# Eight key-weight tiles loaded before the second token block, and a block's squares divided between two engines

**Profile.** How to read it: one execution, slowest core, us unless ns; L and a number is a source line. 1 busy time by engine, 2 the same in 40 slices (tenths; PEclk the granted TensorE clock), 3 DMA queues, 4 the chain that set the end, 5 groups by cost and what they waited for, 6 DMA issues and landing times.

```text
span 3013.3 us, 46594 instructions; the slowest of 8 cores (2995.8 to 3013.3 us)
## 1 busy us (share of the span) xinstructions
PE 2897.4 (96%) x18744; PEld 1801.4 (60%) x18744; DVE 1275.0 (42%) x1531; ACT 621.2 (21%) x1007; POOL 280.5 (9%) x445
## 2 busy tenths in 40 slices
PE   6899999999999999999999999999999999999983
PEld 2368445854444444444444444488888888888731
DVE  3497433251863333333333334455322234222387
ACT  2223100122760011111111111122111111111176
POOL 1000000000000001111111000000011111111000
PEclk9999999999999999999999999999999999999997
DMA  9784924462684469998788657767877887788889
GB/s 160 117 167 78 166 32 69 113 112 84 210 238 85 84 104 149 153 151 151 146 146 150 123 105 149 150 147 175 170 144 131 144 222 162 128 137 179 254 181 212
DMA packets 98514, 435.29 MB, mean 144 GB/s; under 512 B 10112, under 2 KB 10496, under 8 KB 81152
## 3 DMA queue, kind: packets, MB, share of 16 engines
q0 software_dynamic: 69648, 304.18, 59.4%
q1 hardware_dynamic: 28656, 128.14, 12.8%
HBM read 572.86 MB, written 125.83 MB: 232 GB/s over the span
## 4 chain that ended last, share of the span: by engine, by line
PE 84%; DMA 7%; DVE 4%; issue 2%; ACT 1%; DVEq 1%; POOL 0%; SPq 0%; ACTq 0%; POOLq 0%
PE psp L982 31%; PE psp L993 27%; PE psp L683 6%; PE psp L692 4%; PE psp L781 3%; PE psp L775 3%; PE psp L986 3%; DMA out<-xs 3%; PE psp L896 2%; PE psp L874 2%; DMA ud<-Wd 1%; PE psp L739 1%; DMA xc<-xb 1%; DMA ud<-wd_d 1%; DVEq L1676 1%
## 5 line engine op out<-in xcount | busy, mean ns | idle before, releaser
L982 PE MATMUL psp<-hid,un 128*128 128x512 bf16 x2496 | 553.9, 380 | 0.0
L982 PEld LDWEIGHTS psp<-hid,un 128*128 128x128 bf16 x2496 | 244.7, 98 | 296.0 <-issue 3.0
L982 PE MATMUL psp<-h_t,un 128*128 128x512 bf16 x1872 | 416.8, 379 | 1.8 <-ACT tA L1904 1.8
L993 PE MATMUL psp<-ud,d_B 128*128 128x256 bf16 x3584 | 396.8, 273 | 0.0
L993 PEld LDWEIGHTS psp<-ud,d_B 128*128 128x128 bf16 x3584 | 350.7, 98 | 40.6
L982 PEld LDWEIGHTS psp<-h_t,un 128*128 128x128 bf16 x1872 | 183.1, 98 | 222.9 <-issue 2.2
L993 PE MATMUL psp<-ud,d_T 128*128 128x256 bf16 x2688 | 300.3, 273 | 6.4 <-DVE d_T L1553 3.4
L993 PEld LDWEIGHTS psp<-ud,d_T 128*128 128x128 bf16 x2688 | 263.5, 98 | 38.7 <-issue 7.4
L683 PE MATMUL psp<-xc,w 128*128 128x512 bf16 x896 | 198.1, 383 | 8.3 <-DVE xc L1162 8.3
L1921 ACT ACTIVATE tB<-psp 128x512 f32<-128x512 f32 x79 | 47.2, 597 | 667.4 <-PE psp L982 351.1
L1488 DVE TENSOR_TENSOR tA<-psp,tA 128x512 f32<-128x512 f32 x64 | 44.3, 692 | 328.4 <-ACT tA L1935 263.8
(11 more groups left out here) (242 smaller groups left out, 3084.1 us busy)
## 6 DMA issues: line engine op xcount, KB each, us to landing
un<-Wup POOLq DMA_DIRECT2D x128, 512.0 KB, 8.1
ud<-Wd POOLq DMA_DIRECT2D x48, 896.0 KB, 15.4
un<-Wf POOLq DMA_DIRECT2D x60, 512.0 KB, 8.1
pa_d<-st POOLq DMA_DIRECT2D x60, 512.0 KB, 18.7
xc<-xb POOLq DMA_DIRECT2D x16, 1024.0 KB, 50.1
xs<-xn SPq DMA_DIRECT2D x8, 2048.0 KB, 10.9
out<-xs SPq DMA_DIRECT2D x8, 2048.0 KB, 16.2
h_d<-hst SPq DMA_DIRECT2D x64, 256.0 KB, 8.6
```

The costliest lines, as they stand in the source:

```text
L982: mm = t.matmul(psp[:, bank], w[:, 128 * c:128 * c + 128], x[:, c], start=(fresh and c == 0), stop=(c == 15), skip_group_check=True)
L993: mm = t.matmul(psp[:, bank, 256 * jj:256 * jj + 256], x[:, c, tok:tok + 128], w[:, 256 * c:256 * c + 256], start=(fresh and c == 0 and jj ...
```

**Old kernel.**

| | before |
|---|---|
| measured, median of 3 | 3015.65 us |
| profiled execution | 3014.8 us |
| its span, slowest core | 3013.3 us |
| TensorE matmul busy | 2897.4 us (96%) |
| VectorE busy | 1275.0 us (42%) |
| ScalarE busy | 621.2 us (21%) |

**Computes.**

```python
def _layernorm(x, axis=-1, eps=1e-5):
    m = jnp.mean(x, axis=axis, keepdims=True)
    v = jnp.var(x, axis=axis, keepdims=True)
    return (x - m) / jnp.sqrt(v + eps)

def _L0_attn_ref(x, Wqkv, bqkv, Wo, bo):
    ...
    qkv = jnp.einsum('bsc,cf->bsf', x, Wqkv) + bqkv
    qkv = qkv.reshape(B, S, 3, d)
    q, k, v = (qkv[:, :, 0], qkv[:, :, 1], qkv[:, :, 2])
    scale = 1.0 / jnp.sqrt(jnp.float32(d)).astype(x.dtype)
    attn = jnp.einsum('bqd,bkd->bqk', q, k) * scale
    attn = jax.nn.softmax(attn, axis=-1)
    out = jnp.einsum('bqk,bkd->bqd', attn, v)
    return jnp.einsum('bqd,dc->bqc', out, Wo) + bo

x = x + _layernorm(_L0_attn_ref(_layernorm(x, axis=-1), ...), axis=-1)
x = x + _layernorm(_L0_ffn_ref(_layernorm(x, axis=-1), ...), axis=-1)
```

**Patch.** All eight key tiles are loaded ahead of block 3: five into `w1`, three into new buffers `kx` that lie where block 1 is loaded later. Block 2 takes all eight key groups, 0 and 1 of them woven piece by piece, before block 3, and the statistics of block 3 begin between the halves of group 7. Block 3 then takes groups 5, 6, 7, 0 woven, and 1 to 4. In the statistics of blocks 2 and 3 the squares of even pairs of slices are ScalarE's into `sq[0]`, those of odd pairs VectorE's into `sq[1]`, and the sum of a pair of slices is followed at once by that of its squares. The value tiles' loads are placed anew around the load of block 1, and VectorE's sums for block 0 stand at other places among the evictions.

```diff
--- before.py
+++ after.py
@@ -26,10 +26,11 @@
 XORD = (2, 3, 0, 1)
 
 
+KX3 = (5, 6, 7, 0, 1, 2, 3, 4)
+
+
 def o_koth(dc, b):
-    if dc < 4:
-        return 4 * (b - 2) + dc
-    return 2 * dc + (b - 2)
+    return dc if b == 2 else 8 + KX3.index(dc)
 
 
 def o_voth(j, b, tc):
@@ -271,6 +272,7 @@
+    kx = [at(f"kx{n}", [128, 4096], BF16, (176 + 8 * n) * KB) for n in range(3)]

@@ -377,11 +379,12 @@
-    x_ld = [sem(f"x_ld{b}") for b in range(4)]
+    x_ld = [sem(f"x_ld{b}") for b in range(2)]
+    kx_ld, sq_dve = sem("kx_ld"), sem("sq_dve")

@@ -417,6 +420,9 @@
 
     sq_add, own_sum, own_mm = (sem(n) for n in ("sq_add", "own_sum", "own_mm"))
 
+    def k_tile(dc):
+        return w1[dc] if dc < 5 else kx[dc - 5]
+
     def tokens(tc):
         return slice((tc % 4) * 128, (tc % 4) * 128 + 128)
 
@@ -459,37 +465,40 @@
         def load_x(b, p):
             return g.dma_start(xc[b][:, 8 * p:8 * p + 8], xb[b, :, 8 * p:8 * p + 8])
 
-        def load_w1(n):
-            if n >= 5:
-                m = n - 5
-                last = o_koth(m, 3) if m < 8 else o_voth((m - 8) // 2, 3, 3)
-                g.wait_ge(qkv_mm, last + 1)
-            src = Wk[n].rearrange("p a b -> p (a b)") if n < 8 else Wv[n - 8].rearrange("p a b -> p (a b)")
-            g.dma_start(w1[n % 5][:], src).then_inc(w1_ld[n % 5], 16)
+        def load_k(n):
+            ld = w1_ld[n] if n < 5 else kx_ld
+            g.dma_start(k_tile(n)[:], Wk[n].rearrange("p a b -> p (a b)")).then_inc(ld, 16)
+
+        def load_v(n):
+            if n < 5:
+                g.wait_ge(qkv_mm, o_koth(n, 3) + 1)
+            else:
+                g.wait_ge(qkv_mm, o_voth((n - 5) // 2, 3, 3) + 1)
+            g.dma_start(w1[n % 5][:], Wv[n].rearrange("p a b -> p (a b)")).then_inc(w1_ld[n % 5], 16)
 
         for p in range(4):
             load_x(2, p).then_inc(x2_ld[p], 16)
         g.dma_start(gw[:], Wg[:]).then_inc(s_gw, 16)
-        for n in range(4):
-            load_w1(n)
+        for n in range(8):
+            load_k(n)
         for p in range(4):
             load_x(3, p).then_inc(x3_ld[p], 16)
-        load_w1(4)
         for p in range(4):
             load_x(0, p).then_inc(x_ld[0], 16)
-        for n in range(5, 10):
-            load_w1(n)
-        for p in range(4):
+        load_v(0)
+        load_x(1, 0).then_inc(x_ld[1], 16)
+        load_v(1)
+        for p in range(1, 4):
             load_x(1, p).then_inc(x_ld[1], 16)
-        for n in range(10, 16):
-            load_w1(n)
+        for n in range(2, 8):
+            load_v(n)
+
         def load_q(n):
             if n < 4:
-                m = (11, 12, 13, 15)[n]
-                g.wait_ge(qkv_mm, o_voth((m - 8) // 2, 3, 3) + 1)
+                g.wait_ge(qkv_mm, o_voth((3, 5, 6, 7)[n] // 2, 3, 3) + 1)
             else:
                 g.wait_ge(qkv_mm, o_q(n - 4, 1) + 1)
-            s = (1, 2, 3, 0)[n % 4]
+            s = (3, 0, 1, 2)[n % 4]
             g.dma_start(w1[s][:], Wq[n].rearrange("p a b -> p (a b)")).then_inc(w1_ld[s], 16)
 
         def load_own(k, role):
@@ -693,23 +702,37 @@
                               w[:, 256 * cc:256 * cc + 256], start=(c == 0), stop=(c == 31))
             mm.then_inc(qkv_mm, 1)
 
-        def stats(bi, b):
-            if bi > 0:
-                t.wait_ge(st_var, bi)
-            if bi > 1:
-                t.wait_ge(x_ld[b], 64)
-            for p in range(4):
-                if bi < 2:
-                    t.wait_ge((x2_ld if bi == 0 else x3_ld)[p], 16)
-                for c in range(8 * p, 8 * p + 8):
+        def stats(bi, b, es):
+            for e in es:
+                if e == 0 and bi > 0:
+                    t.wait_ge(st_var, bi)
+                if e % 4 == 0:
+                    t.wait_ge((x2_ld if bi == 0 else x3_ld)[e // 4], 16)
+                for c in (2 * e, 2 * e + 1):
                     mm = t.matmul(psp[:, 0], onb[:], xc[b][:, c], start=(c == 0), stop=(c == 31))
-                if p == 3:
+                if e == 15:
                     mm.then_inc(st_sum, 1)
-                for e in range(4 * p, 4 * p + 4):
-                    t.wait_ge(sq_rdy, 16 * bi + e + 1)
-                    t.matmul(psp[:, 1], onb[:], sq[e % 2][:, 0], start=(e == 0), stop=False)
-                    t.matmul(psp[:, 1], onb[:], sq[e % 2][:, 1], start=False,
-                             stop=(e == 15)).then_inc(sq_use, 1)
+                t.wait_ge(sq_dve if e % 2 else sq_rdy, 8 * bi + e // 2 + 1)
+                t.matmul(psp[:, 1], onb[:], sq[e % 2][:, 0], start=(e == 0), stop=False)
+                t.matmul(psp[:, 1], onb[:], sq[e % 2][:, 1], start=False, stop=(e == 15)).then_inc(sq_use, 1)
+
+        def k_pieces(dcs, b, n_rdy):
+            banks = [bank_of(o_koth(dc, b)) for dc in dcs]
+            for p in range(8):
+                t.wait_ge(xc_rdy, n_rdy + p + 1)
+                for dc, bank in zip(dcs, banks):
+                    for c in range(4 * p, 4 * p + 4):
+                        mm = t.matmul(psp[:, bank], k_tile(dc)[:, 128 * c:128 * c + 128], xc[b][:, c],
+                                      start=(c == 0), stop=(c == 31))
+                    if p == 7:
+                        mm.then_inc(qkv_mm, 1)
+
+        def k_half(dc, b, bank, half):
+            for c in range(16 * half, 16 * half + 16):
+                mm = t.matmul(psp[:, bank], k_tile(dc)[:, 128 * c:128 * c + 128], xc[b][:, c],
+                              start=(c == 0), stop=(c == 31))
+            if half == 1:
+                mm.then_inc(qkv_mm, 1)
 
         def own_stats(bi):
             t.wait_ge(st_var, bi)
@@ -726,39 +749,40 @@
             mm.then_inc(rc_mm, 1)
 
         t.wait_ge(s_one, 16)
-        stats(0, 2)
-        for dc in range(4):
+        stats(0, 2, range(16))
+        for dc in range(2):
             t.wait_ge(w1_ld[dc], 16)
-            kq_group(o_koth(dc, 2), w1[dc], xc[2], 0 if dc == 0 else None)
-        stats(1, 3)
-        banks = [bank_of(o_koth(dc, 3)) for dc in range(4)]
-        for p in range(8):
-            t.wait_ge(xc_rdy, 8 + p + 1)
-            for dc in range(4):
-                for c in range(4 * p, 4 * p + 4):
-                    mm = t.matmul(psp[:, banks[dc]], w1[dc][:, 128 * c:128 * c + 128], xc[3][:, c],
-                                  start=(c == 0), stop=(c == 31))
-                if p == 7:
-                    mm.then_inc(qkv_mm, 1)
+        k_pieces((0, 1), 2, 0)
+        for dc in range(2, 7):
+            if dc < 5:
+                t.wait_ge(w1_ld[dc], 16)
+            else:
+                t.wait_ge(kx_ld, 48)
+            kq_group(o_koth(dc, 2), k_tile(dc), xc[2])
+        stats(1, 3, (0, 1))
+        bank = bank_of(o_koth(7, 2))
+        k_half(7, 2, bank, 0)
+        stats(1, 3, (2, 3))
+        k_half(7, 2, bank, 1)
+        stats(1, 3, range(4, 16))
+        k_pieces(KX3[:4], 3, 8)
         t.wait_ge(s_cst, 64)
-        for dc in range(4, 8):
-            t.wait_ge(w1_ld[dc % 5], 16 * (dc // 5 + 1))
-            kq_group(o_koth(dc, 2), w1[dc % 5], xc[2])
-            kq_group(o_koth(dc, 3), w1[dc % 5], xc[3])
+        for dc in KX3[4:]:
+            kq_group(o_koth(dc, 3), k_tile(dc), xc[3])
         r_columns((2, 3), 2)
         t.wait_ge(s_cst, 64)
         for j in range(4):
-            n0, n1 = 8 + 2 * j, 9 + 2 * j
-            t.wait_ge(w1_ld[n0 % 5], 16 * (n0 // 5 + 1))
-            t.wait_ge(w1_ld[n1 % 5], 16 * (n1 // 5 + 1))
+            n0, n1 = 2 * j, 2 * j + 1
+            t.wait_ge(w1_ld[n0 % 5], 16 * (n0 // 5 + 2))
+            t.wait_ge(w1_ld[n1 % 5], 16 * (n1 // 5 + 2))
             for b in (2, 3):
                 for tc in range(4):
                     v_group(o_voth(j, b, tc), w1[n0 % 5], w1[n1 % 5], xc[b], tc)
                 if b == 2 and j in (0, 3):
                     own_stats(2 if j == 0 else 3)
         for dc in range(8):
-            s = (1, 2, 3, 0)[dc % 4]
-            loads1 = 4 if s == 0 else 3
+            s = (3, 0, 1, 2)[dc % 4]
+            loads1 = 2 if s == 3 else 3
             t.wait_ge(w1_ld[s], 16 * (loads1 + dc // 4 + 1))
             for b in (0, 1):
                 kq_group(o_q(dc, b), w1[s], xc[b], (2 + b) if dc == 0 else None)
@@ -1146,6 +1170,14 @@
 
 
     def dve(v):
+        def square(bi, b, e):
+            if e % 4 in (0, 1):
+                v.wait_ge((x2_ld if bi == 0 else x3_ld)[e // 4], 16)
+            if 16 * bi + e >= 2:
+                v.wait_ge(sq_use, 16 * bi + e - 1)
+            x = xc[b][:, 2 * e:2 * e + 2]
+            v.tensor_mul(sq[1][:], x, x).then_inc(sq_dve, 1)
+
         def stats(bi, b):
             v.wait_ge(st_sum, bi + 1)
             if bi > 0:
@@ -1174,7 +1206,7 @@
-                v.wait_ge(sq_rdy, 32 + 16 * b + k + 1)
+                v.wait_ge(sq_rdy, 16 + 16 * b + k + 1)

@@ -1281,25 +1313,28 @@
             v.wait_ge(u_mm, own_done(k, 4))
             v.tensor_mul(Kn[:, 2 * k + 1, 0:512], psp[:, chain_bank(k, 0)], r_rep[0][:]).then_inc(c21, 1)
 
+        for e in range(1, 16, 2):
```

(43 more changed lines are left out.)

**Effect.** New time over old: 1.0042, so close to no change.

Over 18 executions of each kernel, run in turn, the changed kernel takes 1.0042 times as long as the one before, with a 95% interval of 1.0022 to 1.0062. (Executions in which a whole die ran at a lower mean clock, with either kernel and down to 0.81, are left out of this and every other comparison, which leaves 12 of each kernel here.) These 12 fall into two groups: four at 3013.75 to 3016.89 us, and eight at 3031.79 to 3042.24 us. The kernel before has eleven at 3014.51 to 3021.71 us and one at 3038.16 us. The forecast of 3012 us, within 0.2%, was wrong: the kernel was slower.

What follows compares the result with a forecast made beforehand. TensorE was taken to bound the kernel from block 3's centering onward; statistics ending at 119.5 us plus 67.5 put the value groups at 187 us against 189.9, a 3 us gain, giving 3012 us, range 3006.5 to 3016.5.

Steps and rivals of the forecast that it cites:

- the sum: Time to block 3's statistics' end plus what must follow: values start at T+67.5, or 187 us, against 189.9; gain 3 us.
- The front: Stretch up to the end of block 3's statistics: loads, key groups and squares, put at 119.5 us, against 99.2 before.
- The 9 us that the forecast saw cut from the front: Before the value groups: 9 us cut from the front, most of it lost to the reduction.
- The counterweight: Before block 3's first eviction: mean, centering, reciprocal and 14.14 us reduction make VectorE set the pace; TensorE stalls some 3 us.
- It should reach the end: After the value groups: later loads and own blocks' sums have slack, so the 3 us gain should last.
- The case for slower: VectorE's squares and backlog delay block 0's sums and column factors; value groups wait for evictions: about 3022 us; slower, chance 0.06.

**Why the forecast of 3012 us was wrong.**

**The main cause of the measured slowdown was in no term of the sum.** The forecast took 3 us off the start of the value groups and said that this should reach the end; it had no term for a lower clock in the matmuls behind it. That is the step that failed. The comparison that counts came out at 1.0042 (1.0022 to 1.0062) because in 8 of the 12 compared executions a pair of neighbouring cores ran for a time under a third granted clock. In the profiled one it was 0.81 on cores 2 and 3 from 164.5 us on, for 161 us, while TensorE was busy without a break: 768 value matmuls took 100.83 us there and 83.84 us on a core at the full clock. The later of the two started the feed-forward part 27.6 us behind that core and ended 27.0 us behind the latest of the other six. In the seven executions without a profile the low clock is read from the mean clock of the late pair, 0.975 to 0.979. The four executions without it took 3013.75 to 3016.89 us, the eight with it 3031.79 to 3042.24 us. What is argued and not shown is that the change brings this on. The kernel before had at most one such execution among 12, run in turn with these, which speaks for it. Three later sets of the changed kernel, on three chips, had none in 26 compared executions, and the kernel before once had a lower clock for a short part of a run too (mean clocks of 0.978 and 0.977 on one pair, 0.967 and 0.969 on the next). What sets it off stays open. The Trainium skill, "TensorE: Matmul & The Clock Gate", section "What's actually happening", tells of a peak-current limiter that takes a whole die to 13/16 of the 2.4 GHz clock when a third core of it begins dense matmuls, and holds it while the load lasts. The level agrees, 0.81; the extent does not, for cores 0 and 1 of the same die stayed at 1.00 under the same matmuls, and cores 2 and 3 were back at 1.00 from 330 to 350 us with TensorE still busy for all 20 us.

**The front came out right, in part by luck.** I put the centering of block 3 at 119.5 + 1.6 = 121.1 us; on core 7, one of the six at the full clock, it began at 120.98. Three terms made that: the two woven groups of block 2 waiting for the second weight tile (put at 46 us, their first matmul came at 45.94), five groups at 6.9 us, and twelve shared pairs of squares at 2.1 us for two, which took 1.9. Two errors cancelled: the statistics ended at 118.6 us, 0.9 us ahead of the forecast, and the three short VectorE operations behind them took 2.4 us, not 1.6. The 9 us that the forecast saw cut from the front do not follow from its own terms either: four more groups are 27.7 us, the statistics were to end 119.5 - 99.2 = 20.3 us later, and the rest is 7.4 us.

**The counterweight was right in kind and nearly in size.** The forecast said that VectorE would set the pace after this, since the reduction for block 0 now stands ahead of the four evictions, and put the first eviction's end at 157.1 us, 37.6 us behind the end of the statistics; the groups restarted at 156.96 us, 38.4 us behind it. It said that TensorE would stall some 3 us; it stalled 2.9 us on that core, which kept the full clock afterwards, and 4.1 us on core 2. A kernel in which 20 unread matmuls kept the clock up ahead of the woven groups confirms it: they took 27.80 in place of 30.61 us, and the eviction came at 155.68 us all the same.

**One local term was missed: the restart.** I priced the stall by its length and let the four groups behind it run at 27.7 us. They took 29.20, as TensorE came back at the lower of its two clock levels. With the stall filled by 16 unread matmuls the clock stayed up and they took 27.79 us, against 29.47 us unfilled; over the profiles of the changed kernel and of its variants with the stall, that core took 29.2 to 30.6 us, so a restart costs 1.4 to 2.9 us. The value groups so started at 188.03 us, not 187, and the local gain on that core was 1.9 us, not 3. One core says little here: in the profile before, the eight cores start them at 188.2 to 191.5 us, 189.5 in the mean, and the means of the changed kernel are 188.1 us (the six cores at the full clock), and 188.5, 189.7 and 188.5 us in three later profiles.

**"It should reach the end" holds only in part.** In three later sets, without the 0.81 clock, the changed kernel measured 0.9993 (0.9983 to 1.0003), 0.9997 (0.9987 to 1.0007) and 0.9996 (0.9987 to 1.0006) of the kernel before: 1 to 2 us in 3020, and each interval holds 1. The filled stall, which gives back another 1.6 to 2.1 us at the value groups (mean of eight cores), measured 0.9993, 0.9996 and 0.9998, no better. A part of that is shown to be spent again: TensorE waits some 3 us before the softmax products in every kernel, and in the three profiles with the stall filled the clock fell behind that wait on 12 of 24 cores, which then took 124.1 to 124.3 us from the attention scores to the output projection. The other 12, and all 56 cores of seven profiles of kernels without the filled stall, took 122.3 to 122.7 us. The rest is not traced. A gain of 2 us at 188 us is below the scatter of what comes later: within the profile before alone, the cores began the up projection between 902.0 and 911.4 us, though their value groups began within 3.3 us of each other.

**The case for slower named the wrong mechanism.** It was about 3022 us through a backlog of VectorE that holds up the evictions of the value groups. That did not come: on a core at the full clock TensorE goes from key groups to columns to value groups without a wait, and through 768 value matmuls in one stretch of 83.84 us. The time went above 3022 us by the clock.

**What to carry to other kernels.**

Before a long operation is put ahead of an eviction, compare when the producer will need that bank: in the kernel before, a reduction of this kind moved ahead of four evictions cost 8.4 us at the next stage (mean of eight cores) and 9.8 us at the end. Price a new standstill of TensorE as its length plus the restart, here 1.4 to 2.9 us, and when a restart is taken away, look whether the next short wait now has one. Take a local gain as the mean over all cores, not from one. When a change makes an eight-core kernel's times fall into two groups, read the clock of every core before the chain of the slowest, and repeat both kernels on several chips before the difference is laid to the schedule.

**What the runs showed of the hardware that I had not expected.**

- A granted clock of 0.81 on two neighbouring cores alone, for 161 us on each, from 164.5 and 164.7 us on, 4.6 and 5.6 us after their clocks had come back to full. The other six cores ran the same program at 1.00. It, or the late pair with a mean clock of 0.975 to 0.979 that goes with it, came in 11 of 18 executions in one set, on pair 2 and 3 in seven of them, and in none of the 26 compared executions of three later sets, each on a chip of its own.
- The same kernel before measured 3015.65 us in the first three executions and had medians of 3020.04, 3024.68 and 3020.82 us over the compared executions of the three later sets. Such differences between sets are larger than what this change is worth in any of them.
- The order of a reduction and four short evictions cost 9.8 us at the end, with an interval of 6.3 to 14.5 us, for 8.4 us at the stage where it stands.
- A wait of some 3 us left the clock at full on all cores of the kernel before and took it to the lower level on 12 of 24 cores once an earlier stall had been filled, at a price of 1.7 us. Why it fell on some cores and not on others is not shown.
